# Attention probabilities: all 40 tiles of a head split in two, the high half by a second exponential

## The edit

Every tile is split. The high half is no longer a copy of `pt` but a second exponential, from the same scores in PSUM, written rounded; it comes right behind the first one. TensorE may overwrite a score buffer only when the second exponential has read it. The rings of the halves have 8 buffers instead of 7. GpSimd makes ten low halves in a head (eight of 512 columns and two of 384), VectorE the other thirty. The plain float32 product is no longer used.

```diff
-    RING = 7
+    RING = 8
...
-        whole = [i for i, (u, g, k) in enumerate(self.slots) if QG * g < k < QG * g + QG - 1 or (g, k) in ((3, 4), (3, 9), (2, 5), (1, 2))]
-        self.split = [i not in whole for i in range(n)]
+        self.split = [True] * n
         assert sum(self.split) % self.RING == 0
-        self.low = [None if not x else "P" if i in (2, 11, 19, 29) else "D" for i, x in enumerate(self.split)]
+        self.low = [None if not x else "P" if i in (1, 5, 9, 13, 17, 21, 25, 29, 32, 36) else "D" for i, x in enumerate(self.split)]
...
+        def scores_read(eng, h, s):
+
+            if plan.split[s]:
+                high_ready(eng, h, s)
+            else:
+                after(eng, exp_done, N * h + s + 1)
...
                 act.activation(pt[s % plan.RAW][:, c:], p_t[s % 2][:, c:], ACT.Exp).then_inc(exp_done, 1)
-
-            def high(h, s):
-
-                if not exists(h) or not plan.split[s]:
-                    return
-                _, g, k = plan.slots[s]
-                c = masked_columns(g, k)
-                r = plan.ring(s)
-                before = plan.ring_before(h, s)
-                after(act, pv_done, N * before[0] + before[1] + 1)
-                act.wait_ge(exp_done, N * h + s + 1)
-                act.activation(pt_h[r][:, c:], pt[s % plan.RAW][:, c:], ACT.Copy).then_inc(high_made, 1)
+                if plan.split[s]:
+                    r = plan.ring(s)
+                    before = plan.ring_before(h, s)
+                    after(act, pv_done, N * before[0] + before[1] + 1)
+                    act.activation(pt_h[r][:, c:], p_t[s % 2][:, c:], ACT.Exp).then_inc(high_made, 1)
...
                 for s in range(N):
                     exponentials(h, b, s)
-                    high(*back(h, s, 1, N))
...
-            high(H - 1, N - 1)
...
                 before = back(h, s, 2, N)
                 if exists(before[0]):
-                    after(pe, exp_done, N * before[0] + before[1] + 1)
+                    scores_read(pe, *before)
```

## The computation

```python
qkv = hidden_states @ w_attn + b_attn          # 2048 x 1024 @ 1024 x 3072
scores = jnp.einsum('bqhd,bkhd->bhqk', q, k) * SCALE
scores = jnp.where(causal[None, None], scores + bias[None], -jnp.inf)
attn = jax.nn.softmax(scores, axis=-1)
out = jnp.einsum('bhqk,bkhd->bqhd', attn, v).reshape(B, S, HIDDEN)
return out @ w_proj + b_proj
```

## The kernel as it stood

| | |
|---|---|
| time, median of 3 runs | 2736.94 us (2711.03 to 2765.02) |
| profiled execution: its own time, its span | 2733.09 us, 2731.4 us |
| TensorE matmul busy over the span | 2548.1 us (93%) |
| VectorE busy | 1678.2 us (61%) |
| ScalarE busy | 1300.0 us (48%) |
| GpSimd busy | 357.2 us (13%) |
| mean granted TensorE clock | 0.966 |
| TensorE's weight load for the scores, waiting for ScalarE's exponential, 850 to 2150 us | 148.3 us, 243 times |
| ScalarE's exponential waiting for the scores (both matmul lines), 850 to 2150 us | 182.2 + 132.1 us |

### Its profile

The page is one execution under the profiler, slowest core; times in us unless marked ns, Lnnn a source line. Parts: engine busy times, 40 slices in busy tenths (PEclk is TensorE's granted clock), DMA queues, the critical chain, the costliest instruction groups (busy, mean ns, idle before and its releaser), DMA issues. The chain is left out here.

```text
span 2731.4 us, 42753 instructions
## 1 busy us (share of the span) xinstructions
PE 2548.1 (93%) x11776; PEld 1687.2 (62%) x11776; DVE 1678.2 (61%) x2978; ACT 1300.0 (48%) x2688; POOL 357.2 (13%) x305
## 2 busy tenths in 40 slices
PE   7699999999599999999999999999999989998999
PEld 5587777777455555555555554545455547876887
DVE  6722222222278787877788787878787854435544
ACT  2211111111067777777777777767677772102010
POOL 5300000000011111111111111111111113211211
PEclk9899999999789999999999999999999999997999
DMA  5534333333513121313131212213131102112000
GB/s 168 173 103 132 132 132 132 117 123 106 134 37 72 39 70 36 72 36 73 37 73 37 65 45 55 55 38 72 38 72 37 36 23 94 46 38 94 39 31 39
DMA packets 70197, 201.42 MB, mean 74 GB/s; under 512 B 10460, under 2 KB 27868, under 8 KB 63708
## 3 DMA queue, kind: packets, MB, share of 16 engines
q1 hardware_dynamic: 62952, 174.90, 22.8%
q0 software_dynamic: 7040, 24.12, 3.1%
HBM read 122.15 MB, written 76.32 MB: 73 GB/s over the span
## 5 line engine op out<-in xcount | busy, mean ns | idle before, releaser
L916 ACT ACTIVATE pt<-p_t 128x512 f32<-128x512 f32 (+3 forms) x1280 | 671.9, 531 | 374.3 <-PE p_t L1028 203.0
L806 DVE TENSOR_REDUCE top<-p_s 128x1 f32<-128x1024 f32 (+7 forms) x768 | 693.4, 911 | 224.7 <-PE p_s L984 130.6
L1028 PE MATMUL p_t<-qs,ks 100*128 100x512 f32 (+3 forms) x1280 | 513.6, 403 | 19.8 <-issue 17.4
L928 ACT ACTIVATE pt_h<-pt 128x512 fp32r<-128x512 f32 (+1 forms) x896 | 520.9, 581 | 0.1
L866 DVE TENSOR_TENSOR pt_l<-pt,pt_h 128x512 fp32r<-128x512 f32 (+1 forms) x768 | 466.9, 618 | 72.1 <-ACT pt_h L928 69.5
L981 PE MATMUL p_s<-ks,qs 100*128 100x512 f32 (+3 forms) x1280 | 416.2, 395 | 41.3 <-DMA qs<-rows_scratch 24.3
L1028 PEld LDWEIGHTS p_t<-qs,ks 100*128 100x128 f32 x1280 | 242.8, 190 | 338.5 <-ACT pt L916 169.1
L792 POOL TENSOR_TENSOR pt_l<-pt,pt_h 128x512 fp32r<-128x512 f32 x128 | 182.6, 1427 | 1331.8 <-ACT pt_h L928 1079.4
L1048 PE MATMUL p_o<-pt_h,vs 128*65 128x512 f32 (+1 forms) x896 | 354.8, 396 | 0.0
L1050 PE MATMUL p_o<-pt_l,vs 128*65 128x512 f32 (+1 forms) x896 | 333.3, 372 | 0.0
L99 PE MATMUL p_y<-xh,wq_h 128*128 128x512 f32 x768 | 306.5, 399 | 28.2 <-DVE y L511 18.6
(11 more groups left out here) (158 smaller groups left out, 3068.1 us busy)
## 6 DMA issues: line engine op xcount, KB each, us to landing
v_scratch<-v_out SPq DMA_DIRECT2D x32, 784.0 KB, 3.6
vs<-v_scratch SPq DMA_DIRECT2D x32, 784.0 KB
qs<-qh_scratch SPq DMA_DIRECT2D x64, 256.0 KB
ks<-kh_scratch SPq DMA_DIRECT2D x64, 256.0 KB
wq_raw<-in_w_qkv POOLq DMA_DIRECT2D x24, 512.0 KB, 4.2
h_scratch<-w_row SPq DMA_DIRECT2D x16, 512.0 KB, 4.2
qh_scratch<-y_h SPq DMA_DIRECT2D x32, 256.0 KB, 2.8
ql_scratch<-y_l SPq DMA_DIRECT2D x32, 256.0 KB, 3.3
```

What stands on the lines that cost most here:

```text
L806: dve.tensor_reduce(top[:, t, c // CHUNK:c // CHUNK + 1], p_s[buf][:, 0:width], AX_X, ALU.max).then_inc(item_used, 1)
L916: act.activation(pt[s % plan.RAW][:, c:], p_t[s % 2][:, c:], ACT.Exp).then_inc(exp_done, 1)
L928: act.activation(pt_h[r][:, c:], pt[s % plan.RAW][:, c:], ACT.Copy).then_inc(high_made, 1)
L1028: last = pe.matmul(p_t[s % 2][:, c:], ks[b][0:KR, k * P:(k + 1) * P], qs[b][0:KR, g * HALF + c:(g + 1) * HALF], start=True, stop=(k < QG * g))
```

## Expected

The prediction took TensorE to bound the attention stage, with VectorE and ScalarE close behind. It expected 43.1 us a head, 3.3 us less, times 32 is 106 us, which gives 2631 us, range 2565 to 2705.

## Timing with the edit

The kernel now needs 2.3% more time.

The kernel takes 2786.38 us (median of 4 runs, 2783.02 to 2791.4), against 2749.69 us before in the same comparison (2711.03 to 2765.02): the ratio on record is 1.0231, 95% interval 1.0144 to 1.0318. It became slower, clear of the noise; whether by more than 2% stays open. The forecast was 2631 us, 2565 to 2705.

What follows compares the result with a forecast made beforehand.

Steps and rivals of the forecast that it cites:

- about 40 us a head: Attention stage, TensorE: the time it would need per head once every tile is split, against 46.4 us a head before.
- the saving of 6.5 us: Attention, TensorE per head: splitting twelve unsplit tiles saves 2.0, 1.5 and 1.0 us, group starts and score matmuls some 2 more.
- 38 to 40.7 us a head: Attention, ScalarE: 34.4 us busy before, plus at most 7.1 us for exponentials replacing copies, less 0.8 for the cheaper form.
- 39.6 us a head: Attention, VectorE: 37.2 us before plus some 2.4 us for two low halves of 384 and four of 256 columns.
- GpSimd has room: Attention, GpSimd: claimed to have time for its low halves; no size was given.
- 43.1 us a head: Attention: expected time per head with three engines needing 38 to 41 us each, 3.3 us less than before.
- Its strongest way to the slower side: Attention: two score buffers make TensorE and ScalarE alternate, 1.2 us a tile, 48 us a head, kernel near 2788 us.

## Looking back

### Why the prediction was wrong

The main cause of the measured slowdown: GpSimd's ten subtractions a head, eight of them of 1.28 us undisturbed, hold up VectorE's subtractions, which read two inputs from SBUF as they do, by 4.9 us a head. With GpSimd's instructions cut to 8 columns and nothing else changed but that the low buffers are zeroed once, the kernel took 2644.27 us instead of 2786.38, and a head 43.4 us instead of 48.4. That is 3 to 4% less than the kernel before (3.3% below its median of 2734.47 us in that comparison, 3.8% by the recorded ratio of 0.9618): with the holding gone, and most of GpSimd's work gone with it, the change would have been a gain. That it is the reading which holds shows in two kernels that give GpSimd other work in the same places: a memset of the same columns, which reads nothing, left VectorE's subtractions at 0.68 us (2650.14 us), a copy stretched 96 of the 97 that started inside one (2678.43 us).

Point by point:

- The forecast said that TensorE bounds the stage before the change and would need about 40 us a head after it, because a plain float32 product of 512 columns holds it for 0.98 us and two split ones take 0.47. The 40 came out: with all low halves cut to 8 columns TensorE is busy for about 40 us a head. In part this is luck, for the saving of 6.5 us was taken off the head's 46.4 us and not off the 1248.15 / 28 = 44.6 us that TensorE was busy, which would have given 38.1. In the kernel after TensorE is busy 42.1 us a head.
- It put ScalarE at 38 to 40.7 us a head, with a second exponential in place of the copy. In the kernel after it is busy 1011.14 / 26.9 = 37.6 us, a little below that. It is not what bounds the stage. TensorE's matmuls do wait longer for ScalarE, 37.9 us in the 1300 us of 850 to 2150 against 1.7 before, but they still do so (40.2 us) in the kernel with GpSimd cut, which is fast.
- It put VectorE at 39.6 us a head, by scaling each subtraction with its width from the undisturbed 684 ns, and wrote that GpSimd has room. This is the step that failed. VectorE's own work was estimated well: with GpSimd cut it is busy 1143.13 / 30.0 = 38.1 us. But GpSimd's time was taken as free, while part of it is paid for by VectorE, and the 684 ns turned into 856. VectorE is busy 43.6 us a head in the kernel after, and a head takes 48.4.
- It expected 43.1 us a head, for three engines that need 38 to 41 us each and are tied by double buffers. With the holding removed in this way a head takes 43.4 us and the kernel 2644.27 us, near the 2631 forecast. So the figure was good but for the term that was left out; the 2 us or more on top of the busiest engine were a guess, not a sum, and no run takes them apart.
- Its strongest way to the slower side was 2788 us, from two score buffers that make TensorE and ScalarE take turns at 1.2 us a tile. The time came out almost the same, 2786.38, by chance and for another reason. With the high half copied from the first exponential again, so that the score buffer is free after one exponential, the kernel still took 2775.87 us; with all low halves cut to 8 columns and both exponentials kept, it took 2594.18 us, where that mechanism would have kept it above 2740.
- Why six more subtractions on GpSimd buy only 17 us: with GpSimd making four low halves and VectorE 36, the kernel took 2803.55 us, against 2786.38 with ten and thirty. VectorE's total is nearly the same, 1198.92 / 26.7 = 44.9 us a head against 43.6: most of what GpSimd takes over, it takes back by holding.

What the profile before could have told: GpSimd's subtractions of the same shape lasted between 1282 and 1577 ns there. That spread was GpSimd waiting behind VectorE, 87 times in 112. The two engines were already in each other's way, and the one that waited happened to be the one with time to spare. The Trainium skill states the rule in "SBUF — State Buffer", section "Who interferes with whom", and the trace after agrees with it: the 150 subtractions of VectorE (512 columns) that start while GpSimd's has more than 0.15 us to go take 1.31 us on average and up to 1.80, and each ends 0.55 us after GpSimd's; the 111 that run already when GpSimd's starts stay at 0.68.

Whether other slots for its ten subtractions would avoid the holding was not tried, nor was the kernel with all forty on VectorE.

### What to carry to other kernels

Before work goes to GpSimd, ask what it reads and what VectorE reads at that time. Here VectorE's instruction with two SBUF inputs was held by a GpSimd instruction that reads one or two, and not by one that only writes. The length of GpSimd's instructions (some 12 us a head here, an estimate from eight of 1.28 and two of 1.00 us) bounds what this can add to VectorE's load; 4.9 us of it was paid. A spread in the durations of one form on GpSimd, 1282 to 1577 ns in the kernel before, can show that the two engines meet already. When an engine's busy share rises by a change, here from 80% to 90%, compare the mean duration of one form of instruction on both sides: if it grew for the same shape, as from 684 to 856 ns here, part of the busy time is waiting. And where several engines need nearly the same time, here 38 to 41 us a head by the forecast, a few microseconds left out for any of them, 4.9 here, decide the sign of the change.

### What the runs showed of the hardware

- The wait is recorded inside the instruction and counts as busy: VectorE's subtraction of 128x512 shows 0.68 us when free and up to 1.80 us when it starts behind GpSimd's. GpSimd's shows 1.28 us, and 1.52 us on average when it starts inside a low half of VectorE.
- A held subtraction of VectorE ends 0.545 to 0.555 us after GpSimd's, in all 150 cases of the kernel after.
- The engine that is already waiting can be passed over: with GpSimd at four subtractions a head, 26 of GpSimd's 106 in the stretch waited behind two of VectorE's in a row and show up to 2.41 us.
- GpSimd's cost to the kernel rose with the length of its reading instructions: 8 columns 2644.27 us, a copy (median 663 ns) 2678.43 us, the subtraction (median 1288 ns) 2786.38 us; a memset, which reads nothing (median 526 ns), 2650.14 us.
- VectorE's maximum of 1024 columns out of PSUM did not stretch: 1222 ns before, 1216 ns after, and 1215 ns for the 100 of them that overlap a subtraction of GpSimd's.
- The granted TensorE clock in the stretch went from 0.99 to 0.97 as TensorE's busy share fell from 96% to 87%; with GpSimd cut it was 0.98.
